# Loading opT and x in quarters on SyncE's queue, one quarter a head, behind each head's stack loads

**Profile.** One profiled execution on the slowest core, in us unless ns is written; L12 is line 12 of the kernel. 1 busy time (PEld: TensorE's weight loads), 2 busy tenths in 40 slices (PEclk: granted clock), 3 DMA queues, 4 the chain that ended last, 5 costly groups with the idle time before them and its releaser, 6 DMA issues.

```text
span 895.2 us, 11969 instructions; the slowest of 8 cores (885.2 to 895.2 us)
## 1 busy us (share of the span) xinstructions
PE 743.8 (83%) x4361; PEld 496.0 (55%) x4361; DVE 690.1 (77%) x831; ACT 574.2 (64%) x782; POOL 577.3 (64%) x285
## 2 busy tenths in 40 slices
PE   2997887999999999799994999986776666667688
PEld 2786654555555554578752656554454434435476
DVE  4922564767766664785848999999999889999986
ACT  5335365767677777614547677777778887777751
POOL 2601164888878888400005999999688789999940
PEclk9999898999999999899995899996555699898879
DMA  8998365243243110106001499988777979899772
GB/s 257 321 252 220 72 168 162 84 143 108 57 146 107 49 38 1 42 1 188 1 21 52 103 203 201 218 193 176 207 157 135 289 175 177 176 189 186 150 169 94
DMA packets 41106, 127.31 MB, mean 142 GB/s; under 512 B 5572, under 2 KB 5960, under 8 KB 40664
## 3 DMA queue, kind: packets, MB, share of 16 engines
q1 hardware_dynamic: 30472, 80.16, 29.2%
q0 software_dynamic: 10576, 46.40, 28.6%
HBM read 66.05 MB, written 21.04 MB: 97 GB/s over the span
## 4 chain that ended last, share of the span: by engine, by line
PE 58%; DVE 12%; issue 9%; POOL 8%; DMA 7%; ACT 6%; SPq 1%; DVEq 0%; POOLq 0%; ACTq 0%
PE ps L1400 25%; PE ps L1430 14%; PE ps L1528 7%; DVE area_h L1293 6%; PE ps L1757 5%; POOL area_s L734 5%; PE ps L1512 3%; DMA area_acc<-area_w 3%; DMA qk_keep<-k_stack 2%; DVE area_acc L1302 2%; DMA k_stack<-qk_keep 2%; POOL xdT L734 2%; DMA area_dt<-cond 1%; PE ps L1413 1%; POOL area_acc L745 1%
## 5 line engine op out<-in xcount | busy, mean ns | idle before, releaser
L734 POOL TENSOR_TENSOR area_s<-area_u,area_s 128x1024 f32<-128x1024 f32 x86 | 230.0, 2888 | 110.1 <-DVE area_u L1284 106.8
L1757 PE MATMUL ps<-ident,area_h 128*128 128x128 f32 x992 | 169.0, 325 | 90.3 <-DVE area_acc L1302 60.2
L1757 PEld LDWEIGHTS ps<-ident,area_h 128*128 128x128 f32 x992 | 137.9, 168 | 160.3 <-DVE area_acc L1302 91.5
L1293 DVE TENSOR_TENSOR_SCAN area_h<-ps,area_s 128x1024 f32<-128x1024 f32 x86 | 195.6, 2280 | 10.0 <-ACT ps L975 5.4
L886 ACT ACTIVATE area_h<-ps,mask_col 128x512 f32<-128x512 f32 x256 | 157.9, 689 | 55.3 <-PE ps L1400 53.5
L1176 DVE CUSTOM_DVE_ANT_0 area_s<-ps,area_dt 128x1024 f32<-128x1024 f32 x116 | 137.7, 1217 | 59.8 <-PE ps L1400 59.8
L677 POOL TENSOR_TENSOR area_s<-area_s,area_h 128x1024 f32<-128x1024 f32 x48 | 114.7, 2390 | 9.9 <-ACT area_h L886 3.1
L1400 PE MATMUL ps<-k_stack,q_stack 96*128 96x512 f32 x256 | 89.0, 430 | 11.7 <-DMA k_stack<-qk_keep 8.0
L1400 PE MATMUL ps<-q_stack,k_stack 98*128 98x512 f32 x256 | 90.0, 424 | 3.0 <-DMA q_stack<-max_lo 1.5
L937 ACT ACTIVATE area_w<-ps,C_nat 128x512 f32<-128x512 f32 x80 | 53.9, 688 | 41.5 <-PE ps L1757 39.9
L975 ACT ACTIVATE ps<-area_w,negA 128x1024 f32<-128x1024 f32 x64 | 71.7, 1121 | 10.5 <-DVE area_h L1293 9.9
(11 more groups left out here) (205 smaller groups left out, 1370.3 us busy)
## 6 DMA issues: line engine op xcount, KB each, us to landing
area_acc<-area_w POOLq DMA_DIRECT2D x15, 1280.0 KB, 10.3
area_s<-b_rows SPq DMA_DIRECT2D x32, 512.0 KB, 5.8
area_acc<-area_qk POOLq DMA_DIRECT2D x8, 1280.0 KB, 9.8
area_acc<-area_dt POOLq DMA_DIRECT2D x7, 1280.0 KB, 10.6
area_acc<-cond_w SPq DMA_DIRECT2D x12, 512.0 KB, 7.2
q_stack<-qk_keep SPq DMA_DIRECT2D x48, 128.0 KB, 2.6
k_stack<-qk_keep SPq DMA_DIRECT2D x48, 128.0 KB, 3.0
area_u<-cond_w SPq DMA_DIRECT2D x8, 512.0 KB, 12.0
```

The lines of the kernel that those rows point to most:

```text
L734: pool.tensor_tensor(dbu(k), U[:, k // STEPS * DL + dl, :], bb[:, q, :], ALU.mult).then_inc(s_dbu.sem, 1)
L1293: v.tensor_tensor_scan(out=hs[:, r % 2, dl, :], data0=banks(2 * (dl % 2)), data1=dbu(k), initial=0.0, op0=ALU.mult, op1=ALU.add).then_inc( ...
L1757: last = nc.tensor.transpose(ps[:, 4 + n % 2, dl * P:(dl + 1) * P], hs[:, r % 2, dl, n * P:(n + 1) * P], ident[:, :])
```

**Timings so far.**

| What | Value |
|---|---|
| Time, median of 3 runs | 903.62 us (899.76 to 909.99) |
| The profiled execution | 896.9 us |
| Its span, slowest core (core 1) | 895.2 us (cores 885.2 to 895.2) |
| Busy PE / PEld / DVE / ACT / POOL | 743.8 / 496.0 / 690.1 / 574.2 / 577.3 us |
| DMA, mean over the span | 142 GB/s |
| Chain that ended last, by engine | PE 58%, DVE 12%, issue 9%, POOL 8%, DMA 7%, ACT 6% |

**Computes.**

```python
# layer 0
xn = layer_norm(x, norm_w, norm_b)
q, k, v = xn @ q_w + q_b, xn @ k_w + k_b, xn @ v_w + v_b        # 16 heads of 32
y = softmax(q @ k.T, over keys) @ v                              # each head
scale, shift = split(silu(emb) @ emb_w + emb_b)
x = x + silu(layer_norm(y, sb_norm_w, sb_norm_b) * (1 + scale) + shift) @ out_w + out_b
# layer 1
shift, scale, gate = split(silu(c) @ ada_w.T + ada_b)
xn = layernorm(x, ln_g, ln_b) * (1 + scale) + shift
x_in, z = split(xn @ in_proj_w.T)
u = silu(causal_conv4(x_in) + conv_b)
dt_r, B, C = split(u @ x_proj_w.T); dt = softplus(dt_r @ dt_proj_w.T + dt_proj_b)
h[t] = h[t-1] * exp(dt[t] * A) + (dt[t] * u[t]) * B[t];  y[t] = sum_n h[t] * C[t] + u[t] * D
x = x + gate * ((y * silu(z)) @ out_proj_w.T)
```

**Modification.**

`opT` comes in four quarters of 512 KB at heads 1 to 4, and `x` in four quarters at heads 5 to 8, all issued by SyncE behind that head's stack loads; each quarter waits for the one before. GpSimd no longer loads `x` or `out_b`. The gate's round trip through DRAM comes ahead of `opT`. The late groups of `cond_w` are issued behind the stack loads where they were ahead of them, and one a head (heads 1, 2, 3, 4, 5, 6) where the first two were both at head 1. No arithmetic is changed.

```diff
--- before.py
+++ after.py
@@ -554,22 +554,37 @@
 
             place_rows(0)
 
-            sp.wait_ge(*s_fe.at(FRONT - N0_UNITS))
-            sp.dma_start(wpg_raw, opT.rearrange("(k p) c -> p k c", p=P)).then_inc(s_opl.sem, 16)
             sp.wait_ge(*s_gr.at(1))
             sp.dma_start(gate_rows, gate_st[:, :]).then_inc(s_gate.sem, 16)
             sp.wait_ge(*s_gate.at(16))
             sp.dma_start(gate_w, gate_rows.rearrange("k p -> (k p)").partition_broadcast(P)).then_inc(s_opl.sem, 16)
             for head in range(1, H):
                 place_rows(head)
-                for i, at in zip(range(COND_EARLY + COND_PACED, COND), (1, 1, 3, 4, 5, 6)):
+                done = head - 1
+                if done < H - STACKS:
+
+                    sp.wait_ge(*s_rf.at(RING_AT["probs", (done + 1) * NT - 1, 1] + 1))
+                    load_stack(done + STACKS, done % STACKS)
+                for i, at in zip(range(COND_EARLY + COND_PACED, COND), (1, 2, 3, 4, 5, 6)):
                     if at == head:
                         load_cond(i)
-                done = head - 1
-                if done < H - STACKS:
-
-                    sp.wait_ge(*s_rf.at(RING_AT["probs", (done + 1) * NT - 1, 1] + 1))
-                    load_stack(done + STACKS, done % STACKS)
+                if 1 <= head < 5:
+
+                    sp.wait_ge(*s_fe.at(FRONT - N0_UNITS))
+                    sp.wait_ge(*s_opl.at(16 * head))
+                    rows = slice(2 * (head - 1) * P, 2 * head * P)
+                    sp.dma_start(wpg_raw[:, 2 * (head - 1):2 * head, :], opT[rows, :].rearrange("(k p) c -> p k c", p=P)
+                                 ).then_inc(s_opl.sem, 16)
+                if head == 5:
+                    sp.dma_start(ob_bc, out_b.partition_broadcast(P)).then_inc(s_ob.sem, 16)
+                if 5 <= head < 9:
+
+                    sp.wait_ge(*s_cb.at(1))
+                    if head > 5:
+                        sp.wait_ge(*s_x.at(16 * (head - 5)))
+                    rows = slice(2 * (head - 5) * P, 2 * (head - 4) * P)
+                    sp.dma_start(X[:, 2 * (head - 5):2 * (head - 4), :], x[rows, :].rearrange("(n p) d -> p n d", p=P)
+                                 ).then_inc(s_x.sem, 16)
                 if head == 8:
 
                     sp.wait_ge(*s_v.at(NT))
@@ -676,13 +691,9 @@
                     first = PT[:, head * NT % SLOTS, :] if m == 1 else PT_sum
                     pool.tensor_tensor(PT_sum, first, PT[:, (head * NT + m) % SLOTS, :], ALU.add).then_inc(s_ps.sem, 1)
 
-                if head == 0:
-                    pool.dma_start(X, x.rearrange("(n p) d -> p n d", p=P)).then_inc(s_x.sem, 16)
-                    pool.dma_start(ob_bc, out_b.partition_broadcast(P)).then_inc(s_ob.sem, 16)
                 if 2 <= head < 6:
                     q = head - 2
-                    if q == 0:
-                        pool.wait_ge(*s_opl.at(32))
+                    pool.wait_ge(*s_opl.at(16 * (q + 2)))
                     pool.tensor_tensor(wpg_raw[:, 2 * q:2 * q + 2, :], wpg_raw[:, 2 * q:2 * q + 2, :],
                                        gate_w.unsqueeze(1).to_broadcast([P, 2, D]), ALU.mult).then_inc(s_wg.sem, 1)
                     pool.wait_ge(*s_wg.at(q + 1))
@@ -690,9 +701,9 @@
                                    area_xT[:, q, :]).then_inc(s_wgs.sem, 16)
 
                 if head == 6:
-                    pool.wait_ge(*s_x.at(16))
                     pool.wait_ge(*s_ob.at(16))
                 if 6 <= head < 10:
+                    pool.wait_ge(*s_x.at(16 * (head - 5)))
                     for n in range(2 * (head - 6), 2 * (head - 5)):
                         pool.tensor_tensor(X[:, n, :], X[:, n, :], ob_bc, ALU.add).then_inc(s_xob.sem, 1)
```

More of the change, by code:

```diff
@@ L564, in _ @@
                 place_rows(head)
-                for i, at in zip(range(COND_EARLY + COND_PACED, COND), (1, 1, 3, 4, 5, 6)):
-                    if at == head:
-                        load_cond(i)
                 done = head - 1
@@ L572, in _ @@
                     load_stack(done + STACKS, done % STACKS)
+                for i, at in zip(range(COND_EARLY + COND_PACED, COND), (1, 2, 3, 4, 5, 6)):
+                    if at == head:
+                        load_cond(i)
+                if 1 <= head < 5:
[13 more added lines that the diff above has]
+                                 ).then_inc(s_x.sem, 16)
                 if head == 8:
```

**Predicted.** Attention was taken as bound by TensorE, gapless except in the first two heads. From 903.6 us, 8.1 us won and some 6 us lost to three stalls gave 901.5 us, range 895 to 907.

**Effect.** New time over old: 1.0151, so slower.

The changed kernel takes 914.29 us (median of 11 runs) against 899.76 us for the kernel before (median of 11 runs too): a ratio of 1.0151, 95% interval 1.0118 to 1.0184, so slower by 1.5%, or 0.0151 x 899.76 = 13.6 us; the medians are 14.5 us apart. Its profiled execution took 914.29 us. Every median is over all runs of a kernel, while ratios and their intervals leave out the slow runs, those in which some of the cores lagged clearly behind the rest at a lower clock.

What follows compares the result with a forecast made beforehand.

Steps and rivals of the forecast that it cites:

- up to 8.1 us won: First heads of attention: moving 4 MB of transfers away saves TensorE waits of 1.5 and 4.9 us plus 1.7 us slow restart.
- a slow restart: After TensorE's longer idle in the first heads, sixteen small matmuls take 1.91 us, not 1.07; estimated 1.7 us in all.
- three stalls of 1.5 to 2.5 us give back some 6 us: Steps 29, 45 and 61: VectorE waits for late cond_w groups ahead of the division, stalling TensorE; some 6 us lost.
- the likeliest loss: Three TensorE stalls behind VectorE's late cond_w groups in attention, some 6 us in all, set against 8.1 us won.
- the slower case: Late groups share queues with quarters, stalling TensorE 4 us each plus slower restarts: 12 to 15 us lost, about 909 us.
- a group that lands at 190 us against a need at 187.0: cond_w group 17, for step 45: behind stack loads ending at 184.5 it lands at 188.9, perhaps 190 beside a quarter.

**Why the prediction was wrong.**

The main cause of the slower time: the change issues the late groups of cond_w (512 KB each, which VectorE sums and awaits in pairs) behind the loads of a coming head's stacks of q and k, and the last group of each pair lands too late for VectorE three times, in heads 3, 5 and 7. On the slowest core VectorE stands 12.3 us in all, the division of a head stands behind it, and TensorE, with some 0.6 us of slack there (on core 1 a wait of 5.57 us on VectorE made 5.01 us on TensorE), idles 3 times 4.5 us and then runs for 5 to 7 us at the lower of its two clocks (0.50 of full). With cond_w put back ahead of the stack loads, and nothing else, the stretch from head 0 to head 15 went from 248.2 to 228.9 us; with cond_w used three steps later and every transfer left in place it was 228.5 us on the undisturbed cores, and the ratio to the kernel before 0.996 in place of 1.015. (The 248.2 us are from one chip and the other two from another; a head without a wait takes 15.0 to 15.3 us on both.) With cond_w alone moved in the kernel before, the time rose by 2.0%.

**The gain was forecast nearly right.** The prediction had up to 8.1 us won by taking opT and x out of the first heads: two idle times of TensorE of 1.5 and 4.9 us and a slow restart. In the traces of the kernel before and the changed one, both from one chip, the head with these waits went from 20.3 to 15.0 us, 5.3 us as a mean of the cores. The kernel with the quarters and the old cond_w order, on the other chip, shows 228.9 us from head 0 to head 15 against 234.6, 5.7 us. On the core whose trace the forecast read it is 237.1 against 228.7 us, 8.4 us; that core had the longest wait for a stack of the eight (4.9 us, where core 4 had 2.4 us).

**The mechanism of the loss was forecast, its size was not.** The step that failed is the term "three stalls of 1.5 to 2.5 us give back some 6 us". From the row maxima of head 2 to those of head 8, the mean core of the changed kernel lost 19.5 us against the kernel without the stalls (111.0 and 91.5 us), three times the forecast. About 11.0 us of this is idle time of TensorE, and 8.5 us is the same matmuls at a lower clock, which the term had at nothing. On the slowest core it is 115.2 us against 91.6 us: 23.6 us more, made of these parts:

- 13.5 us of idle TensorE behind VectorE, against the 4.5 to 7.5 us forecast. The landing was taken as 4.4 us, measured for groups issued ahead of the stack loads. Here the three took 5.4, 7.3 and 6.6 us, counted from issue to the start of VectorE's sum, in company of a quarter of opT or x, and twice of the store of gated opT as well. The forecast had named "perhaps" one more microsecond for the quarter.
- 1.4 us of waiting for a stack.
- The rest, 8.7 us, is slow matmuls after each idle time, as the two windows of core 0 show, the changed kernel first and then the one with cond_w ahead of the stacks: the same 799 matmuls keep TensorE busy for 100.0 us against 90.8, at a mean granted clock of 0.90 against 1.00 (in each line the window and its length, then busy us and count of PE, PEld, DVE, ACT and POOL, then the granted clock, DMA share and GB/s).

```profile
142.23:257.42 115.19, 99.96 (x799) 56.12 (x798) 71.93 (x132) 64.78 (x108) 72.86 (x35) 0.90 0.43 113
...
134.90:226.46 91.56, 90.81 (x799) 52.44 (x798) 68.14 (x132) 64.69 (x108) 75.18 (x35) 1.00 0.48 137
```

The prediction had put this restart into its gain (1.7 us after one idle time) but left it out of the likeliest loss; it had it only in the slower case, with 12 to 15 us lost and 909 us. That it matters by itself shows in the kernel before with cond_w alone moved: on core 4 TensorE's three idle times there were 2.0 us each, as forecast, and still head 2 to head 8 took 103.8 us against 91.6, twice the idle time.

**GpSimd has a part in the stalls, which the forecast left out.** VectorE's sum over a group of cond_w takes 1.22 us when nothing holds it up. After the first wait it started while GpSimd was in an addition, and took 3.08 us, ending 1.07 us after GpSimd:

```profile
154.86 2.34 POOL L692 TENSOR_TENSOR area_s<-area_s,area_h 128x1024 f32<-128x1024 f32 x1
155.19 3.08 DVE L1133 CUSTOM_DVE_ANT_0 area_acc<-area_acc,area_dt 128x1024 f32<-128x1024 f32 x1 [3.20 <-DMA area_acc<-cond_w]
```

On this core 1.9 us of the first stall and 1.0 us of the third (2.25 us long) are that. Of the 24 sums that came late in the changed kernel, 20 ended 1.07 to 1.10 us after one of GpSimd's additions. So a stall has steps: ten landings that VectorE awaited for 1.8 to 2.8 us cost TensorE 2.0 to 2.3 us each, and thirteen that it awaited for 3.1 to 5.0 us cost 4.5 us each, wherever in this range they came; the remaining one, awaited for 5.6 us, cost 5.0. The page "SBUF — State Buffer" of the Trainium skill, section "SBUF: two separate sides", says that a VectorE instruction with two inputs in SBUF and a GpSimd instruction that reads SBUF hold a shared port in turn, whichever starts first for its whole length. The trace agrees: the sum over cond_w has two such inputs, and its 3.08 us are the rest of GpSimd's addition and 1.07 us more.

**The slower side was underrated.** The range went to 907 us and the chance of slower by over 1% was 0.07. Yet the prediction's own figures lead there: a group that lands at 190 us against a need at 187.0, less 0.6 us of slack, is a stall of 2.4 us, and with the restart of 1.7 us after each of three, 3 x (2.4 + 1.7) = 12.3 us are lost, 903.6 - 8.1 + 12.3 = 907.8 us. Later landings, GpSimd's share and restarts of 2.8 us each in the mean (8.5 us for three) make up the rest. The sum also started from 903.6 us, the median of three runs, where eleven gave 899.76: it forecast 2.1 us less than the kernel before, and 14.5 us more were measured.

**What to carry to other kernels.**

When a transfer is moved back in a queue, look up its deadline, the instruction that uses it, in the same timeline, and count landing times in the company it will have, not those of the old place. A late landing on an engine that is off the critical path still costs if something the bound engine needs stands behind it in that engine's order, and each such idle time costs the slow restart as well, here nearly as much as the idle time itself. Data that is not needed yet can be used some steps later: that gave back all of the loss here without moving a transfer.

**What the runs showed of the hardware that was not expected.**

- With the waits gone, the time did not fall as the work did. As a median over runs, the core in the middle took 883.4 us both with cond_w ahead of the stacks and with it used later, against 888.6 us before, but the slowest core often was in a pair of neighbouring cores at a lower clock: in 5 of 6 and 5 of 10 runs, against 3 of 15 of the kernel before. In one trace cores 6 and 7 had a granted clock of 0.81 through 130 to 190 us while cores 4 and 5 of the same die had 1.00; in another core 2 had 0.78 in 450 to 550 us and core 1 had 0.90. Whether fuller heads bring this about was not tried; it stays open.
- The Trainium skill, "TensorE: Matmul & The Clock Gate", section "Seeing it yourself", tells of a current limit that takes a whole die to 13/16 of the clock once three of its cores run dense matmuls. The 0.81 fits the figure; in the trace here two of the die's four cores had it and two had not, and the measurement decides.
- On core 0 of the changed kernel an idle time of 4.5 us on TensorE made the head 7 us longer (22.2 to 22.3 us against 15.3) and the one behind it another 0.5 to 1.3 us (15.8 to 16.6 us; the longest of these has a wait of 1.4 us for a stack in it).
- A short idle time costs in proportion no less: the ten of 2.0 to 2.3 us in the changed kernel made their heads 3.7 to 4.8 us longer (19.0 to 20.0 us). On core 4 TensorE idled for 2.18 us until 154.01 us, took its first two matmuls at full clock (0.74 us), and only then fell to a granted clock of 0.50, from 155 to 161 us.
